# Two-layer gated cross-attention with experts on 8 cores: shapes of two groups of TensorE products and the order of the opening

**Profile.** How to read it: one execution, slowest core, us unless ns; L and a number is a source line. 1 busy time by engine, 2 the same in 40 slices (tenths; PEclk the granted TensorE clock), 3 DMA queues, 4 the chain that set the end, 5 groups by cost and what they waited for, 6 DMA issues and landing times. The chain is left out here.

```text
span 504.3 us, 15443 instructions; the slowest of 8 cores (495.7 to 504.3 us)
## 1 busy us (share of the span) xinstructions
PE 433.7 (86%) x5951; PEld 249.3 (49%) x5951; DVE 375.9 (75%) x892; ACT 354.3 (70%) x658; POOL 329.1 (65%) x367
## 2 busy tenths in 40 slices
PE   1478799999999987999876689999998979999996
PEld 1132455555555544555443356666775745433331
DVE  5914698888988866898886678776949577887553
ACT  3345577878888855778645789899997568886553
POOL 1123487877888865688765888899998100195665
PEclk9956799999999988999999799999999989999999
DMA  4154656665465535653201211111100000000000
GB/s 120 42 121 136 198 167 170 184 179 145 135 175 168 135 98 173 187 144 98 75 1 45 63 42 46 43 44 44 43 2 1 2 1 0 2 1 0 22 0 23
DMA packets 33413, 41.29 MB, mean 82 GB/s; under 512 B 4483, under 2 KB 26395, under 8 KB 33340
## 3 DMA queue, kind: packets, MB, share of 16 engines
q1 hardware_dynamic: 26428, 34.00, 22.9%
q10 hardware_dynamic: 6912, 6.29, 5.1%
HBM read 31.37 MB, written 8.91 MB: 80 GB/s over the span
## 5 line engine op out<-in xcount | busy, mean ns | idle before, releaser
L533 DVE TENSOR_REDUCE mx<-P 128x16 bf16<-128x1024 f32 x64 | 77.4, 1209 | 28.2 <-PE P L268 26.0
L912 POOL TENSOR_TENSOR HL<-HS,HH 128x512 f16<-128x512 f32 x72 | 82.5, 1158 | 13.7 <-ACT HH L857 13.0
L472 POOL TENSOR_TENSOR zh<-ES 128x512 f32<-128x512 f32 x64 | 82.1, 1283 | 11.6 <-ACT ES L407 11.6
L407 ACT ACTIVATE ES<-P 128x1024 f32<-128x1024 f32 x64 | 65.5, 1023 | 10.3 <-PE P L278 9.5
L855 ACT ACTIVATE HS<-P,WR 128x512 f32<-128x512 f32 x72 | 51.0, 708 | 11.9 <-PE P L740 10.8
L481 POOL TENSOR_TENSOR VV<-v,rz 128x256 f32<-128x256 f32 x64 | 39.7, 621 | 27.5 <-DVE rz L545 22.2
L460 POOL TENSOR_TENSOR x<-xg,x 128x512 f16<-128x512 f32 x16 | 18.6, 1162 | 52.5 <-ACT x L354 46.5
L268 PE MATMUL P<-QM,KS 96*64 96x256 f16 x512 | 43.3, 294 | 10.9 <-DMA KS<-qk_scratch 5.8
L763 PE MATMUL P<-WL,HH 128*128 128x128 f16 x288 | 51.7, 219 | 0.0
L763 PE MATMUL P<-WH,HL 128*128 128x128 f16 x288 | 51.7, 219 | 0.0
L763 PE MATMUL P<-WH,HH 128*128 128x128 f16 x288 | 51.7, 219 | 0.0
(11 more groups left out here) (357 smaller groups left out, 1348.7 us busy)
## 6 DMA issues: line engine op xcount, KB each, us to landing
qk_scratch<-qk SPq DMA_DIRECT2D x32, 256.0 KB, 4.3
QM<-qk_scratch SPq DMA_DIRECT2D x192, 32.0 KB
KS<-qk_scratch ACTq DMA_DIRECT2D x48, 128.0 KB
WR<-in_experts SPq DMA_DIRECT2D x9, 514.5 KB, 3.7
xg<-in_xT SPq DMA_DIRECT2D x16, 256.0 KB, 4.4
cg<-in_ctxT SPq DMA_DIRECT2D x16, 256.0 KB, 4.9
WR<-in_experts SPq DMA_DIRECT2D x8, 384.0 KB, 4.3
X<-in_xT SPq DMA_DIRECT2D x1, 512.0 KB, 6.7
```

The source lines that it names most:

```text
L407: nc.scalar.activation(ES[:, n % ERING], s, ACT.Exp, scale=DH ** -0.5 / WSCALE ** 2).then_inc(exped, 1)
L472: nc.gpsimd.tensor_tensor(zh[:, n % ZRING], e[:, :, 0:L // 2], e[:, :, L // 2:L], ALU.add).then_inc(halved, 1)
L533: nc.vector.tensor_reduce(mx[:, n % 2], S[n % 2].rearrange("p u (h l) -> p (u h) l", l=L), AX.X, ALU.max).then_inc(maxed, 1)
L912: nc.gpsimd.tensor_tensor(HL[:, n % 2, c], HS[:, n % 2, c], HH[:, n % 2, c], ALU.subtract).then_inc(low_done, 1)
```

**Starting point.**

- time, median of 2 runs: 508.85 us (507.89 to 509.81)
- profiled execution: time, span of its slowest core: 506.36 us, 504.3 us
- spans of the cores: 495.7 to 504.3 us
- busy over the span: PE 433.7 us, DVE 375.9, ACT 354.3, POOL 329.1
- 60 to 200 us (attention): PE busy 129.0 of 140, DVE 117.1, ACT 105.9, POOL 109.5
- 430 to 465 us (experts of the second layer): PE busy 34.5 of 35, DVE 29.1, ACT 28.2, POOL 20.9
- 485 us to the end: PE busy 15.1 of 19.3, POOL 11.4
- table load of ScalarE at the head of the attention: at 10.24 us, 1.28 us
- last product of the first q projection; scaling of it on VectorE: at 19.25 us, 0.63 us; at 23.09 us
- query loads of the first group issued; first score product: from 28.35 us for 5.44 us; at 37.6 us
- query loads of the second group issued: from 42.91 us
- score products, all of them: 37.6 to 257.0 us
- their waits for transfers: KS 12.0 us, QM 11.3 us, of which 5.9 us between 60 and 200 us
- granted TensorE clock: 0.68 in 20 to 30 us, 0.50 in 30 to 40, 0.67 in 40 to 60, 0.98 in 60 to 200

**Task.**

```python
def _L0_xattn_ref(queries, keys, values, Wq, bq, Wk, bk, Wv, bv, Wo, bo):
    q = (queries @ Wq + bq).reshape(N, L, H, D)
    k = (keys @ Wk + bk).reshape(N, S, H, D)
    v = (values @ Wv + bv).reshape(N, S, H, D)
    sm = jnp.einsum('nlhd,nshd->nlhs', q, k) / math.sqrt(D)
    sm = jax.nn.softmax(sm, axis=1)
    attn = jnp.einsum('nlhs,nshd->nlhd', sm, v).reshape(N, L, H * D)
    return attn @ Wo + bo

def _L1_ffn_ref(x, gate_weight, e_score_correction_bias, experts_gate_up, ...):
    ...                                  # scores, 6 of 32 experts per token -> combine [T, E]
    def expert_step(acc, inp):
        gu, dn, c = inp
        g = xf @ gu[:I].T
        u = xf @ gu[I:].T
        o = jax.nn.silu(g) * u @ dn.T
        return (acc + c[:, None] * o, None)
    routed, _ = jax.lax.scan(expert_step, jnp.zeros_like(xf), (experts_gate_up, experts_down, combine.T))
    sh = jax.nn.silu(xf @ shared_gate_w.T) * (xf @ shared_up_w.T)
    return (routed + sh @ shared_down_w.T).reshape(b, s, h)

x = x + tanh(g_xattn[0]) * L0_xattn(layernorm(x), ctx, ctx, ...)
x = x + tanh(g_ffn[0]) * L0_ffn(layernorm(x), ...)
x = x + tanh(g_xattn[1]) * L1_xattn(layernorm(x), ctx, ctx, ...)
x = x + tanh(g_ffn[1]) * L1_ffn(layernorm(x), ...)
```

**Change tried.** The subtraction of the maximum is issued as two products of 64 weight columns each, one behind the other, for the two halves of the output partitions. The spreading products of the second layer take all 128 rows of `rows_of` and `ct`, and `ct` is zeroed first. In the opening VectorE makes `minus`, clears the half of QM that the first group uses and, later, the other half; v32 and VV are cleared by GpSimd; the third part of the first group's query loads goes out from ScalarE's queue; the first key loads stand ahead of a logarithm on ScalarE; the table load moves to the end of the block before.

```diff
@@ sync
-                if j == 0:
-                    sp.wait_ge(zeroed, 1)
-                for var_, half in enumerate((0, 1, 0)):
-                    src = scratch[p, 0, half].rearrange("(g h d) t -> h d g t", g=QG, h=HQ)
-                    for hh in range(HQ):
-                        a = 32 * var_ + DH * hh
-                        nc.sync.dma_start(QM[a:a + DH, p, :, hh, :], src[hh]).then_inc(stacked[p], 16)
+                if j < 2:
+                    sp.wait_ge(zeroed, j + 1)
+                for var_ in range(NVAR if j else NVAR - 1):
+                    stack_queries(nc.sync, p, var_)
@@ shared by sync and scalar
+        def stack_queries(eng, p, var_):
+            src = scratch[p, 0, (0, 1, 0)[var_]].rearrange("(g h d) t -> h d g t", g=QG, h=HQ)
+            for hh in range(HQ):
+                a = 32 * var_ + DH * hh
+                eng.dma_start(QM[a:a + DH, p, :, hh, :], src[hh]).then_inc(stacked[p], 16)
@@ tensor
+            def in_halves(out, weights, right, **flags):
+                for rows in (slice(0, 64), slice(64, 128)):
+                    last = nc.tensor.matmul(out[rows], weights[:, rows], right, skip_group_check=True, **flags)
+                return last
...
                 for u in range(2):
-                    last = nc.tensor.matmul(S[n % 2][:, u, :].rearrange("p (h l) -> p h l", l=L), W["minus"][:],
-                                            mx[:, n % 2, HB * u:HB * u + HB].unsqueeze(2).to_broadcast([128, HB, L]),
-                                            start=False, stop=True, skip_group_check=True)
+                    last = in_halves(S[n % 2][:, u, :].rearrange("p (h l) -> p h l", l=L), W["minus"][:],
+                                     mx[:, n % 2, HB * u:HB * u + HB].unsqueeze(2).to_broadcast([128, HB, L]),
+                                     start=False, stop=True)
@@ scalar
+                if j == 0:
+                    act.wait_ge(zeroed, 1)
+                    stack_queries(nc.scalar, p, NVAR - 1)
...
+                if t == 1 and i + 1 == 0:
+                    stack_keys(0)
                 if t == 1 and has(i + 2):
                     logarithm(i + 2)
-                if t == 1 and has(i + 1):
+                if t == 1 and i + 1 > 0 and has(i + 1):
                     stack_keys(i + 1)
-            nc.scalar.preload_act_table_set(TABLES)
@@ gpsimd
+                    if i + 2 == 0:
+                        nc.gpsimd.memset(v32[:].rearrange("p a b h e d -> p (a b h e d)"), 0.0).then_inc(v_zeroed, 1)
+                        nc.gpsimd.memset(VV[:].rearrange("p b u q g e d -> p (b u q g e d)"), 0.0).then_inc(v_zeroed, 1)
@@ vector
-            nc.vector.memset(QM[:].rearrange("p a b c d -> p (a b c d)").bitcast(I32), 0).then_inc(zeroed, 1)
-            nc.vector.memset(v32[:].rearrange("p a b h e d -> p (a b h e d)"), 0.0).then_inc(zeroed, 1)
-            nc.vector.memset(VV[:].rearrange("p b u q g e d -> p (b u q g e d)"), 0.0).then_inc(zeroed, 1)
+            def clear_queries(p):
+                nc.vector.memset(QM[:, p].rearrange("p b c d -> p (b c d)").bitcast(I32), 0).then_inc(zeroed, 1)
             nc.vector.tensor_scalar(W["minus"][:], W["ident"][:], -1.0, None, ALU.mult).then_inc(minus_made, 1)
+            clear_queries(0)
...
                     q_low(i + 2)
+                    if i + 2 == 0:
+                        clear_queries(1)
@@ second layer
-        ct = sb("ct", [TURNED, GO, TG], F16)
+        ct = sb("ct", [128, GO, TG], F16)
...
-                nc.tensor.matmul(BW[w % 2], C["rows_of"][0:TURNED, k], ct[:, b, :], start=True, stop=True).then_inc(spread_rows, 1)
+                nc.tensor.matmul(BW[w % 2], C["rows_of"][:, k], ct[:, b, :], start=True, stop=True).then_inc(spread_rows, 1)
...
-                nc.scalar.activation(ct[:, j, :], BTR[j], ACT.Copy).then_inc(turned_out, 1)
+                if j == 0:
+                    act.wait_ge(ct_cleared, 1)
+                nc.scalar.activation(ct[0:TURNED, j, :], BTR[j], ACT.Copy).then_inc(turned_out, 1)
...
+            nc.gpsimd.memset(ct[:].rearrange("p g t -> p (g t)").bitcast(I32), 0).then_inc(ct_cleared, 1)
@@ shared constants, scalar
+            nc.scalar.preload_act_table_set(TABLES)
```

More of the change, by code:

```diff
@@ L54 @@
 SEMAPHORES = """
-x_loaded0 x_loaded1 ctx_loaded0 ctx_loaded1 zeroed q_done k_done v_done v_out qk_stored stacked0 stacked1
+x_loaded0 x_loaded1 ctx_loaded0 ctx_loaded1 zeroed v_zeroed q_done k_done v_done v_out qk_stored stacked0 stacked1
 scored maxed shifted exped halved minus_made summed inverted v_scaled pv_done x1_done scores_ready w_loaded0
@@ L65 @@
 d_filled d_prepared d_sums_out e_cv e_cv_out e_stats e_x3_seen e_x_out e_xn_turned f_hi_kept d_x2_seen
-d_x2_moments d_weighed d_spread d_ab e_waves e_waves_out e_halved e_y_made f_lo_early e_combined
+d_x2_moments d_weighed d_spread d_ab e_waves e_waves_out e_halved e_y_made f_lo_early e_combined e_cleared
 """.split()
@@ L123, in attention @@
         own_loaded, zeroed, ctx_summed = sem("own_loaded"), sem("zeroed"), sem("ctx_summed")
+        v_zeroed = sem("v_zeroed")
         x_hi, x_lo, c_hi, c_lo = sem("x_hi"), sem("x_lo"), sem("c_hi"), sem("c_lo")
@@ L285, in pv @@
                 if n == 0:
-                    pe.wait_ge(zeroed, 3)
+                    pe.wait_ge(v_zeroed, 2)
                 pe.wait_ge(v_scaled, n + 1)
@@ L387, in v_evac @@
                 if j == 0:
-                    act.wait_ge(zeroed, 2)
+                    act.wait_ge(v_zeroed, 1)
                 for hh in range(2):
@@ L479, in scale_v @@
                 if n == 0:
-                    pool.wait_ge(zeroed, 3)
+                    pool.wait_ge(v_zeroed, 2)
                 nc.gpsimd.tensor_tensor(VV[:, b, :, :, 0:3:2].rearrange("p u q g e d -> p (u q) g (e d)"),
@@ L1239, in second_layer @@
         y_out, stored = sem("f_y_out"), sem("f_stored0")
+        ct_cleared = sem("e_cleared")
         SLOW = FC * SLOTS
```

**Effect.** The edit saved 2.8% of the run time.

The changed kernel took 493.51 us (median of 11), beside 508.53 us for the kernel before on the same chips: ratio 0.9723, 95% interval 0.9685 to 0.9761, so about 14 us or 2.8% faster. The profiled execution took 493.65 us, its slowest core spans 491.8 us.

The account below looks back on a forecast made before the run. TensorE was taken as busy 129 of 140 us in attention and full from 430 to about 487 us; the opening waited on VectorE's clear. 508.85 - 3.5 - 4.5 - 5 = 495.9, taken as 496.5 us, range 490 to 503.

Parts of the forecast that it names:

- Spreading products: Expert products: 128 rows remove 0.1 us ahead of and behind each 64-row product; 0.19 us times 27 products, 5 us.
- Subtraction of the maximum: Attention: overlapping halves at the scores' width save 0.1 us per tile, 6.4 us over 64; waits for transfers leave 4.5 us.
- Opening: Start: shorter clear and earlier table load bring first scores 4.5 us forward, moved query transfers 2 us more; 3.5 us at the end.
- the 2 us: Opening: a third of the twelve query transfers on the second queue brings the first scores some 2 us more forward.
- the 3 us taken off again for the second group: Opening: issues ahead of the second group's logarithm on ScalarE, and that group's transfer waits, leave 3.5 us at the end.
- halves run one after the other: Rival, attention: subtraction halves don't overlap, costing 27 us over 64 tiles, ending near 527 us; slower overall given 0.05.
- transfers eat the attention's share: Rival, attention: transfers take its gain, only 6 to 8 us remain in all, near 502 us; no chance of its own.

**Why the prediction was right.**

The forecast was 496.5 us, 12 us less, and 14 to 15 us came off: a ratio of 0.9723 (0.9685 to 0.9761), 493.5 us against 508.5. The main cause is the sum of three parts that add up: run alone on the kernel before, the opening's edits gave a ratio of 0.987, the spreading products over 128 rows 0.9898, the subtraction of the maximum in two halves of 64 columns 0.9957; 6.6 + 5.2 + 2.2 = 14.0 us beside 14.1 for the whole, each part known to 2 or 3 us. By the span averaged over cores and executions the parts are 5.7, 5.2 and 3.8 us, and the whole 14.5. The two larger ones are an opening in which the first query scaling no longer waits for a clear (19.3 instead of 23.1 us), and the gaps of 0.1 us at either side of every 64-row product, now gone, where TensorE is busy for 34.5 of 35 us.

- **Spreading products: right, and in size.** I read 0.32 us behind a 64-row product, where its neighbours follow each other in 0.22, and counted 0.19 us for each of 27 products, 5 us. Alone they gave 5.2 us. The stretch fell from 55.0 to 49.4 us on every core, and 0.6 us was given back behind it, where GpSimd bounds the end: from 484 us on, 54% of the chain that ended last before the change was GpSimd's work on the last halves. With 96 rows instead of 128 the stretch was 49.5 us, so it is the fall to 64 rows that costs. The page "TensorEngine Tiling (Array Packing)" of the Trainium skill, section Tiling Modes, says that changing the tiling mode drains the engine, and lists 64 rows as a mode of its own; the traces agree, with 0.1 us for each change.
- **Subtraction of the maximum: right in mechanism, probably too large in size.** The step was that halves of 64 columns overlap like the scores and that a gap of 0.1 us per tile goes, 6.4 us over 64 tiles, of which 4.5 us would reach the end. Four half products took 0.46 us where two whole ones had taken 0.53, and the scores' interval fell from 0.56 to 0.54 us: the 0.10 us was there. The time fell by 2.2 us (0 to 4.3 by the interval; 3.8 us by the average over cores, known to about 1.4 us). So 4.5 us is too large by 0.7 to 2.3 us, and the second of the two measures can't tell it from right. If it is too large, the term mis-sized is what the rest of the loop gives back, for tiles also wait for the maximum, for transfers and for VectorE's results. The traces don't show more given back: with the halves alone these waits came to 17.6 us between the first and the last score, beside 17.8 before (mean of the cores, one execution each), and with the whole change to 18.4. Where the missing part went stays open. The table ahead of the forecast gave this loss too much ground: its 12.0 and 11.3 us of waits for key and query transfers count weight loads beside products; TensorE's products alone waited 5.8 and 5.0 us on that core.
- **Opening: right in direction, too small in size, and two of its steps missed.** I expected the first scores 4.5 us earlier from the clears and the table load and 2 us more from the third of the query loads moved to ScalarE's queue, but only 3.5 us at the end, since those issues delay the second group's logarithm. The whole opening gave 6.6 us by the timed runs, 5.7 us by the average over cores. With the clears and table load alone the first score came 5.3 us earlier (32.1 instead of 37.4 us), and with the moved loads as well also at 32.1. The first step that failed is the 2 us. The moved loads did end the wait for the query loads, which was 1.0 to 3.0 us on every core with the clears and table load alone and is there on one core of eight with them. But the logarithm that they delay by 2.1 us stands ahead of the first score too, and not only of the second group: TensorE makes the second group's key, query and value projections before that score, and the last product of these started at 31.9 instead of 29.9 us. The second step that failed is the 3 us taken off again for the second group. In the kernel before, what that group's first score waited for last was, by the profile, its key loads, on all eight cores (0.8 to 2.7 us); the query loads had gone out some 5 us ahead of them. ScalarE issues them behind the third group's logarithm, in the midst of the first group's tiles, so they follow the first score and not the second group's logarithm: they went out at 41.7 instead of 47.2 us. The second group's first score came 4.8 us earlier (50.0 instead of 54.8 us) and the last score of all 5.0 us (mean of the cores each time).
- **The rivals.** That halves run one after the other, 27 us more, is out by the 0.46 us. That transfers eat the attention's share, so that 6 to 8 us remain and the time is near 502 us, was the closer one: the attention's share did come out smaller, but not at nothing, and no trace puts the loss on transfers. Its time doesn't follow from my own terms either: with nothing from the attention the other two leave 8.5 us, which is 500.4 us.

That the sum held is in part luck: the attention was counted 0.7 to 2.3 us too large, the opening 2.2 to 3.1 us too small, and the two errors cancelled for the most part. Only the spreading part was right by itself.

**What to carry to other kernels.**

Read TensorE's gaps from start to start wherever its products change in rows or in width. Where it is full, padding a 64-row product with zeros to 96 or 128 rows, or giving it the width of its neighbours, takes out 0.1 us at each change for the price of one clear; put the remaining change of width where the engine waits anyway, not behind the wait (argued, not shown: with it behind the wait the kernel took some 3 us more, which is near the noise). Before you move loads to another engine's queue, look at what stands behind them there and who needs it: four moved loads ended one wait and put the same 2 us ahead of the same product. And look what a long clear at the start stands in front of: here clears moved out of the way of a product's result that had waited 3.7 us longer, with an earlier table load, gave 3.4 to 4.5 us of the kernel's time.

**What the runs showed that I hadn't expected.**

- Products of 96 rows and of 128 rows follow each other without a gap (0.21 and 0.22 us), products of 64 rows don't (0.31 and 0.32 us).
- Products of 32 columns and 512 columns of input run four at a time: eight of them took 0.55 us from start to start, gap included, as long as two whole ones (0.53 us).
- The first group's query loads, 12 issues of about 0.34 to 0.45 us on one queue, gave the first score no later (32.1 us) than 8 on one queue and 4 on another, although with the 12 it waited 1.0 to 3.0 us for them: the 4 on ScalarE's queue made another wait of the same length.
- The second group's query loads went out sooner after the store to DRAM that they need, where that store was issued further behind the loads ahead of it. In the four kernels that issue it 0.4 to 0.6 us behind the last of these loads, the query loads came 6.7 to 7.5 us after the store; in the four that issue it 2.1 to 2.3 us behind, 5.1 to 5.5 us after it (means of the cores). The cause isn't shown, and the second group's first score mostly waited for its key loads, not for these.
- The parts add up in the time (14.0 us of 14.1, each known to 2 or 3 us) although all of them feed one pipeline.
